# Bias of the guard scores added in quarters of the TensorE array

**Profile.** The page is one execution under the profiler, slowest core; times in us unless marked ns, Lnnn a source line. Parts: engine busy times, 40 slices in busy tenths (PEclk is TensorE's granted clock), DMA queues, the critical chain, the costliest instruction groups (busy, mean ns, idle before and its releaser), DMA issues.

```text
span 1215.3 us, 38424 instructions; the slowest of 8 cores (1210.3 to 1215.3 us)
## 1 busy us (share of the span) xinstructions
PE 1090.0 (90%) x16907; PEld 536.6 (44%) x16954; DVE 988.4 (81%) x1444; ACT 790.2 (65%) x1218; POOL 302.8 (25%) x211
## 2 busy tenths in 40 slices
PE   4889999999999999999999999999999999557884
PEld 1453545445453535353536353545454455123331
DVE  5447898988889888888888888888989888875853
ACT  1537576676767675758676767676766767336665
POOL 6011313131313131304041312213131310101444
PEclk9889999999999999999999999999999999678897
DMA  3001010102010102010100101011101000279996
GB/s 97 3 3 39 3 37 27 44 3 72 3 72 4 71 3 72 2 73 2 59 16 37 38 37 36 38 36 38 37 25 49 3 37 12 95 181 206 279 313 171
DMA packets 41743, 72.06 MB, mean 59 GB/s; under 512 B 8728, under 2 KB 35232, under 8 KB 37610
## 3 DMA queue, kind: packets, MB, share of 16 engines
q1 hardware_dynamic: 35074, 44.59, 13.5%
q10 hardware_dynamic: 3176, 16.81, 3.4%
q0 software_dynamic: 3328, 8.20, 2.2%
HBM read 34.84 MB, written 33.62 MB: 56 GB/s over the span
## 4 chain that ended last, share of the span: by engine, by line
PE 72%; DVE 13%; ACT 6%; SPq 3%; issue 2%; DMA 2%; POOL 1%; another core or an unknown queue 1%; ACTq 0%; POOLq 0%; DVEq 0%
PE ps L649 10%; PE ps L733 9%; PE ps L720 9%; PE ps L628 6%; PE ps L664 6%; PE ps L615 5%; PE ps L552 5%; DVE mx L1165 5%; PE ps L565 4%; PE ps L581 3%; PE ps L508 3%; PE ps L516 3%; ACT rows_out L867 3%; SPq L287 2%; PE ps L587 2%
## 5 line engine op out<-in xcount | busy, mean ns | idle before, releaser
L418 POOL TENSOR_TENSOR rstd<-var,half_neg 128x32 f32<-128x32 f32 x32 | 186.7, 5834 | 789.4 <-DVE var L1144 789.4
L948 ACT ACTIVATE rows_in<-ps 128x512 f32<-128x512 f32 x256 | 132.2, 602 | 113.5 <-PE ps L628 113.3
L993 ACT ACTIVATE rows_in<-ps,hidden 128x512 f32<-128x512 f32 x256 | 156.0, 688 | 62.8 <-PE ps L720 62.8
L1165 DVE TENSOR_REDUCE mx<-ps 128x8 bf16<-128x512 f32 x256 | 162.6, 682 | 30.5 <-PE ps L587 30.5
L1183 DVE SCALAR_TENSOR_TENSOR rows_in<-rows_in,channels 128x1024 f32<-128x1024 f32 x128 | 164.0, 1281 | 6.4
L1183 DVE SCALAR_TENSOR_TENSOR f<-x,channels,f 128x1024 f32<-128x1024 f32 x128 | 163.0, 1281 | 5.6 <-issue 0.3
L876 ACT ACTIVATE rows_in<-ps,vecs,qmask 128x512 f32<-128x512 f32 x128 | 99.6, 778 | 95.1 <-PE ps L552 94.2
L720 PE MATMUL ps<-z,w 64*128 64x512 f32 x512 | 134.5, 635 | 9.8 <-DVE z L1254 8.8
L649 PEld LDWEIGHTS ps<-rows_in,v 128*64 128x64 f32 x4096 | 124.7, 138 | 22.8 <-issue 22.1
L649 PE MATMUL ps<-rows_in,v 128*64 128x64 f32 x4096 | 133.5, 223 | 0.4 <-DVE z L1303 0.4
L733 PE MATMUL ps<-rows_in,hidden 128*64 128x512 f32 x512 | 123.8, 605 | 0.0
(11 more groups left out here) (194 smaller groups left out, 1529.2 us busy)
## 6 DMA issues: line engine op xcount, KB each, us to landing
rows_out<-in_x SPq DMA_DIRECT2D x16, 1024.0 KB, 5.8
rows_in<-y_scratch SPq DMA_DIRECT2D x10, 1024.0 KB, 12.5
y_scratch<-f ACTq DMA_DIRECT2D x8, 1024.0 KB, 4.6
y_scratch<-rows_in ACTq DMA_DIRECT2D x7, 1024.0 KB, 4.5
out<-rows_out SPq DMA_DIRECT2D x28, 192.0 KB
out<-rows_out POOLq DMA_DIRECT2D x28, 192.0 KB, 6.0
rows_in<-y_scratch SPq DMA_DIRECT2D x3, 896.0 KB, 14.5
rows_in<-y_scratch SPq DMA_DIRECT2D x3, 768.0 KB, 17.1
```

Source lines behind the costliest of these rows:

```text
L418: return tt(rstd[:], var[:], half_neg[:], ALU.pow).then_inc(S[signal], 1)
L948: actf(prob[:, o % 2, b, :], ps[:, s_bank + b, :], ACT.Exp).then_inc(S["exp_done"], 1)
L993: actf(hid[:, k % 2, j, :], ps[:, f_banks[j], :], ACT.Gelu, bias=b_1[:, j // 2:j // 2 + 1]).then_inc(S["gelu_done"], 1)
L1165: V.tensor_reduce(mx[:].rearrange("p (a c) -> p a c", c=32)[:, 2 * (j % 2):2 * (j % 2) + 2, c0:c0 + 4], ps[:, guard_bank(k, j // 2) + j % ...
```

**Old kernel.**

- time, median of 3 (lowest to highest): 1218.15 us (1216.74 to 1219.01)
- the profiled execution's own time: 1217.04 us
- its span, slowest core (all cores): 1215.3 us (1210.3 to 1215.3)
- busy share: TensorE matmul, its weight loads: 90%, 44%
- busy share: VectorE, ScalarE, GpSimd: 81%, 65%, 25%
- bias matmuls L581: number, busy time: 256, 83.2 us
- row maxima L1165: number, busy time, idle before: 256, 162.6 us, 30.5 us (for L587)
- granted TensorE clock, mean of this core: 0.967 of full
- chain that ended last: TensorE, VectorE: 72%, 13%
- of it L581, and VectorE's L1165: 3%, 5%

**Computes.**

```python
attn = jnp.einsum('bhnd,bhmd->bhnm', q, k) * scale
bias = rpb_table[idx.reshape(-1)].reshape(N, N, nh).transpose(2, 0, 1)
attn = jax.nn.softmax(attn + bias[None], axis=-1)      # windows of N = 64 tokens, 4 heads of 16
```

**Patch.** The bias of a guard is added by four matmuls of 64 rows by 64 columns in place of two of 128 by 128. For s = 0 they are the array's blocks on the diagonal, for s = 1 the two others: rows 0 to 63 of the array then write PSUM partitions 64 to 127 and the other way round. For these a second copy of the bias, with the two heads of a pair exchanged, is made once in the setup by four further matmuls.

```diff
-        bias_g = sb("bias_g", [128, 2, 64], BF16)
+        bias_g = sb("bias_g", [128, 4, 64], BF16)
...
                 for hp in range(2):
-                    last = nc.tensor.transpose(ps[:, 3, 64 * hp:64 * hp + 64],
-                                               bias_t[0:64, 2 * hp:2 * hp + 2, :].rearrange("p h n -> p (h n)"),
-                                               ident[0:64, 0:64])
+                    nc.tensor.transpose(ps[:, 3, 64 * hp:64 * hp + 64],
+                                        bias_t[0:64, 2 * hp:2 * hp + 2, :].rearrange("p h n -> p (h n)"),
+                                        ident[0:64, 0:64])
+                    for h2, to in enumerate((upper, lower)):
+                        last = mm(ps[to, 3, 128 + 64 * hp:192 + 64 * hp], bias_t[0:64, 2 * hp + 1 - h2, :],
+                                  ident[0:64, 0:64], start=True, stop=True)
                 last.then_inc(S["prep_mm"], 1)
...
                 for s in range(2):
                     if n and (k, hp) != (2, 0):
                         pe.wait_ge(S["guard_max"], 16 * g + n + s - (3 if k >= 2 else 1))
-                    mm(ps[:, bank + s, :], ident_bf[:], bias_g[:, hp:hp + 1, :].broadcast_to([128, 8, 64]),
-                       start=True, stop=False, skip_group_check=True)
+                    for half, h in halves():
+                        mm(ps[(upper, lower)[half ^ s], bank + s, :], ident_bf[h, h],
+                           bias_g[h, 2 * s + hp:2 * s + hp + 1, :].broadcast_to([64, 8, 64]),
+                           start=True, stop=False, skip_group_check=True)
...
-                V.tensor_copy(bias_g[:], ps[:, 3, 0:128].rearrange("p (a m) -> p a m", a=2)).then_inc(S["ready"], 1)
+                V.tensor_copy(bias_g[:], ps[:, 3, 0:256].rearrange("p (a m) -> p a m", a=4)).then_inc(S["ready"], 1)
```

**Estimate beforehand.** VectorE was taken to set the pace in the guards' stretch. Savings of 0.26 + 0.06 = 0.32 us a tile in 15 tiles, 4.8 us, taken from 1218.15 us gave 1213.4 us, range 1208 to 1218.

**Outcome.** New time over old: 1.0017, so close to no change.

| | before | changed |
|---|---|---|
| time, median (lowest) of 20 runs each | 1217.76 us (1215.9) | 1220.24 us (1216.31) |
| ratio to before, with its 95% interval | | 1.0017 (1.001 to 1.0023) |
| span of the profiled execution, slowest core | 1215.3 us | 1219.4 us |
| its fastest core | 1210.3 us | 1208.2 us |
| one tile undisturbed (from one transpose of the maxima to the next) | 63.44 us | 63.14 us |

Both kernels were timed once more, on another chip: there the ratio was 1.0003 (0.9992 to 1.0014). So the change brings no gain, and 0 to 0.2% of loss, though an undisturbed tile (one at full clock) is 0.30 us shorter, as it was meant to be.

What follows compares the result with a forecast made beforehand.

Steps and rivals of the forecast that it cites:

- Quarter matmuls run side by side: Bias matmuls of each guard: four 64x64 ones take about 0.28 us instead of 0.54, where both halves may start together.
- VectorE sets the pace in this stretch: Guard stretch of a tile, 408 to 421.6 us: VectorE never idles; one later guard, at 421.97, gives 0.26 us a tile.
- The first guard is worth another 0.06 us: Guard at 409.5, which delays the projection: 0.1 us at most, entered as 0.06 us a tile.
- the sum of 0.32 us a tile: Guards at 421.97 and 409.5 together: 0.26 + 0.06 us a tile, in 15 tiles 4.8 us.
- Most of the 33 us of TensorE time is not on the path: Over 128 guards: 33 us of TensorE time saved, mostly off the path; savings ahead of a guard waiting for maxima become waiting.
- The rival: the four weight loads don't hide: Guards on the path: unhidden loads and a fourth issue cost 0.1 us each, 6 us in all, 1224 us; chance of slower 0.06.

**Why the prediction was wrong.**

The cause of the outcome: behind the last guards of a tile TensorE's clock falls to half more often, and that takes back what the change wins. An undisturbed tile went from 63.44 to 63.14 us; but the tiles with such a fall, counted over 13 tiles on each of 8 cores, rose from 12 to 44 of 104 (in a second pair of profiles from 11 to 30), and each costs 1.1 or 2.4 us. Over 13 tiles that was 3.9 us won and 6.4 us lost per core in the first pair, and 3.9 won and 3.6 lost in the second. Over the timed runs the mean core came out even (1212.8 us, as in the one execution of the kernel before whose cores are on record for that chip) or 1.5 us ahead (on another chip). But the falls are spread unevenly over the cores: the slowest one lay 5.0 and 4.4 us above the mean, where it was 2.4 us before, and the slowest core is the time.

Point by point:

- *Quarter matmuls run side by side, 0.26 us less per guard.* Right in kind, too large in size. From its start to that of the products the bias took 0.34 to 0.37 us in place of 0.54, so 0.17 to 0.20 us less. The fifth guard of the tile, guard (2,0), also started its bias 0.15 us sooner behind the projections ahead of it, which the prediction had no term for, and so VectorE's wait for it shrank by 0.31 us, from 1.26 to 0.95.
- *VectorE sets the pace in this stretch, and of the later guards only (2,0) is worth something, 0.26 us a tile.* Right for a tile at full clock, and a bit more: with the new form in this guard alone an undisturbed tile took 63.12 us, 0.32 us less than before, and with it in all guards 63.14 us.
- *The first guard is worth another 0.06 us.* It was worth nothing, by those same two numbers. That the sum of 0.32 us a tile came close to the measured 0.30 is luck: it had the bias 0.06 to 0.09 us too short and a first guard that gives nothing, and lacked the earlier start.
- *Most of the 33 us of TensorE time is not on the path, and what is saved there turns into waiting.* This is the step that failed. The prediction put that waiting at nothing, and the three guards behind (2,0) have no term in it. Time saved in them lengthens the stretch in which TensorE waits for VectorE to make the FFN's normalised input (rstd and z2): not busy for 1.95 us in place of 1.42 in the 10 us looked at. There or just behind, the granted clock went from 1.00 to 0.5 for 3.4 or 6.8 us, just where the FFN's matmuls set the pace (eight of them took 3.78 in place of 2.33 us). With the new form in all guards but the bias matmuls of the last three issued twice, that idle time was 1.35 us, and the clock fell in 2 tiles of 104. With no 64x64 bias matmul in any tile, but the bias of these three guards cut to half its columns, it was 1.95 us, and the clock fell in 78.
- *The rival: the four weight loads don't hide, 0.1 us more per guard, 1224 us.* It named a loss, but for a reason that isn't there: a guard got shorter, not longer, and only where its second half waits for VectorE was the bias longer (0.91 in place of 0.81 us), with no loss to the tile.

It could have been seen ahead. The kernel before already idled 1.42 us in that place, and its granted clock already fell there in 12 of 104 tiles; the mean of 0.967 on the page doesn't show that, since most of what it lacks to 1 lies in the first 110 and the last 160 us of the kernel.

The Trainium skill, "TensorE: Matmul & The Clock Gate", section "A second HAM failure mode: psum-queue depth-cycling", tells of a kernel in which TensorE "micro-idles between MM groups frequently enough that HAM oscillates" between two clocks (HAM is the block that sets TensorE's clock). The traces agree: waits of 0.16 and 0.99 us with work between them stood ahead of the fall at 427.03 us.

What is left open: idle time alone doesn't set the count. At the same 1.95 us, the kernel with the halved bias had 78 falls in 104 tiles and the changed kernel 44 and 30; at 1.40 us, the kernel with the new form in guard (2,0) alone had none, and the kernel before, at 1.42 us, 12 and 11. Each time the kernel with the 63.1 us tile has fewer than the one with the 63.4 us tile, but why the length should matter, and whether it is the length, was not tried. And in one execution of the changed kernel some core had seven or eight falls in 13 tiles and another none or one; what tells these cores apart is not shown. That the two better kernels gain 6 to 8 us rests on the cores of the first die of one chip, whose second die was slowed under every kernel. Of the 7.6 us of the kernel with the new form in guard (2,0) alone, the shorter tiles are 16 x 0.32 = 5.1 us; that the rest comes from the falls it no longer has is an estimate.

**What to carry to other kernels.**

Where TensorE waits for another engine, shorter TensorE work ahead of the wait isn't free: it can cost the clock of the work behind it, as it did here. Shorten the one piece that another engine waits for (here one guard of eight) and leave the rest as long as it is, or fill it. And before forecasting, split the mean granted clock by stretch: falls that already happen in a place, if only in one tile of nine, tell that the clock is at risk there.

**What was unexpected of the hardware.**

- The same program on the cores of one chip got different clocks: in the changed kernel's profile core 3 had one low tile of 13 and core 7 eight, with spans of 1208.2 and 1215.0 us.
- Removing work made the kernel slower: with half of the bias columns of three guards left out, the first die's slowest core took 1226.4 us in place of 1215.2, 0.9% more.
- Issuing three guards' bias matmuls twice, pure extra work beside the changed kernel, brought the falls down from 44 and 30 tiles of 104 to 2, and the first die's slowest core to 1209.0 us, 0.5% less than before the change.
- The falls come in two lengths, 3.4 and 6.8 us, and TensorE works through most of them (6.44 of 7 us busy in the one shown).
- Four 64x64 matmuls in the four quarters of the array, 512 bf16 columns each, took 0.34 to 0.37 us to the start of the next work, against 0.54 us for two of 128x128.
